# Mixture layers: gated values kept in PSUM, weighing moved to the vector engine, weight sums to pool

## The edit

The gated values no longer go to SBUF: `gate_first` and `gate_second` write to the PSUM banks, the vector engine weighs them there (`weigh`), and the high and low parts are read from there. Pool, which weighed before, now makes the weight sums, which the vector engine made. The down products of a tile are done two tiles later instead of one, and the seven products come in another order. Three tiles instead of two are plain. The x sums are made after the gates of the second tile instead of ahead of the routing, and their low parts on the vector engine instead of pool.

```diff
+FIRST = 3
...
-        ROUNDS = NT // 2 - 1
+        ROUNDS = NT // 2 - 3
...
-                    m3(t)
-                    down(t - 1, 1, 1)
+                    return last
...
+                def tile(t):
+
+                    bank = p_a[slot(t, 2)]
+                    wait(pe, up_lo_ready, t, 1, 1)
+                    if t == 3:
+                        pe.wait_ge(silu_done, 6)
+                    else:
+                        wait(pe, hid_lo_done, t, 2, -2)
+                    product(t, bank, A11, X11, True, m1_done)
+                    down(t + (-2), 1, 0)
+                    down(t + (-2), 0, 0)
+                    wait(pe, gated_done, t, 2, -1)
+                    product(t, p_cc, S3, T3, True, m7_done)
+                    wait(pe, m1_copied, t, 1, 1 - FIRST)
+                    product(t, bank, R2, P2, False, m6_done)
+                    down(t + (-2), 1, 1)
+                    if t == 3:
+                        pe.wait_ge(gated_done, 6)
+                    else:
+                        wait(pe, hid_lo_done, t, 2, -1)
+                    product(t, p_b, A12, X21, True, m2_done)
+                    wait(pe, u2_copied, t, 1, 1 - FIRST)
+                    product(t, bank, S1, T1, False, m5_done)
+                    down(t + (-2), 0, 1).then_inc(down_done, 1)
+                    wait(pe, m7_copied, t, 1, 1 - FIRST)
+                    product(t, p_cc, A22, P4, False, m4_done)
+                    wait(pe, c22_done, t, 1, 1 - FIRST)
+                    product(t, bank, S4, X22, False, m3_done)
...
+                gate_up(2, 0)
+                gate_up(2, 1)
                 pe.wait_ge(x_sum_lo_ready, 4)
-                with pe.Fori(0, ROUNDS - 1) as g:
+                tile(FIRST)
+                with pe.Fori(0, ROUNDS) as g:
                     for r in range(2):
-                        tile(Step(g, r + 2, 2))
+                        tile(Step(g, r + FIRST + 1, 2))
                 tile(NT - 2)
-                last_tile(NT - 1)
-                for c in range(2):
-                    for o in range(NK):
-                        down(NT - 1, c, o, stop=True)
+                tile(NT - 1)
+                last_down(NT - 2)
+                last_down(NT - 1)
...
                     if width == SUMS:
-                        wait(act, summed, t, 1, -1)
+                        wait(act, summed, t, 1, 1 - FIRST)
                     else:
-                        act.wait_ge(up_loaded[t], 16)
+                        act.wait_ge(up_loaded[t % 2], 16 * (t // 2 + 1))
                     nc.scalar.activation(up_hi[slot(t, 2)][:, 0:width], w_up[slot(t, 2)][:, 0:width],
...
                 def split_down(t):
                     act.wait_ge(down_loaded[slot(t, 2)], uses(t, 2) * 16 + 16)
-                    wait(act, down_done, t, 2, -1)
+                    wait(act, down_done, t, 1, -1)
                     nc.scalar.activation(down_hi[slot(t, 2)][:], w_down[slot(t, 2)][:],
                                          ACT.Copy).then_inc(down_hi_ready, 1)
...
 
                 def silu_second(t):
-                    wait(act, m3_done, t, 1, -1)
-                    nc.scalar.activation(act_g[1][:], p_a[slot(t, 2)][:], ACT.Silu, scale=-1.0).then_inc(silu_done, 1)
+                    bank = p_a[slot(t, 2)]
+                    wait(act, m3_done, t, 1, 1 - FIRST)
+                    nc.scalar.activation(bank[:], bank[:], ACT.Silu, scale=-1.0).then_inc(silu_done, 1)
 
...
                 def high(t, c):
 
                     wait(act, hid_done, t, 2, c + 1)
-                    nc.scalar.activation(hid_hi[slot(t, 2)][c][:], hid[c][:], ACT.Copy).then_inc(hid_hi_done, 1)
+                    src = p_a[slot(t, 2)] if c else p_b
+                    nc.scalar.activation(hid_hi[slot(t, 2)][c][:], src[:], ACT.Copy).then_inc(hid_hi_done, 1)
 
                 def tile(t, more=True):
-                    copy_m7(t)
+                    if t == FIRST:
+                        silu(2, 1)
+                    else:
+                        silu_second(t + (-1))
                     copy_m1(t)
+                    if t == FIRST:
+                        early_high(2, 0)
+                    else:
+                        high(t + (-1), 0)
                     if more:
                         split_up(t + 1)
-                    high(t + (-1), 1)
                     copy_u2(t)
+                    copy_m7(t)
+                    if t == FIRST:
+                        early_high(2, 1)
+                    else:
+                        high(t + (-1), 1)
                     silu_first(t)
                     split_down(t)
-                    high(t, 0)
-                    silu_second(t)
...
-                def weigh(t, c):
+                def sum_weights(t):
+
+                    tile_w = w_up[slot(t, 2)]
+                    pool.wait_ge(up_loaded[slot(t, 2)], uses(t, 2) * 16 + 16)
+                    nc.gpsimd.tensor_tensor(blocks(tile_w, S3, 2, 3), blocks(tile_w, A11, 1, 3),
+                                            blocks(tile_w, A21, 1, 3), ALU.subtract).then_inc(differed, 1)
+                    wait(pool, differed, t, 1, 1 - FIRST)
+                    nc.gpsimd.tensor_tensor(blocks(tile_w, R2, 2, 2), blocks(tile_w, S3, 0, 2),
+                                            blocks(tile_w, A22, V - A22, 2), ALU.add).then_inc(summed, 1)
+
+                def early_weigh(t, c):
                     if c == 0:
-                        pool.wait_ge(coef_loaded[slot(t, 2)], uses(t, 2) * 32 + 32)
-                    wait(pool, gated_done, t, 2, c + 1)
-                    nc.gpsimd.tensor_tensor(hid[c][:], gated[c][:], coef[slot(t, 2)][:, c * 512:(c + 1) * 512],
+                        pool.wait_ge(coef_loaded[t % 2], t // 2 * 32 + 32)
+                    pool.wait_ge(gated_done, 2 * t + c + 1)
+                    nc.gpsimd.tensor_tensor(hid[c][:], gated[c][:], coef[t % 2][:, c * 512:(c + 1) * 512],
                                             ALU.mult).then_inc(hid_done, 1)
 
-                def tile(t, more=True):
-                    weigh(t + (-1), 1)
-                    if more:
-                        split_up(t + 1)
-                    weigh(t, 0)
-                    split_down(t)
+                def tile(t):
+                    sum_weights(t + 1)
+                    split_down(t + (-1))
+                    split_up(t + 1)
 
...
                 split_down(1)
-                weigh(1, 0)
-                with pool.Fori(0, ROUNDS - 1) as g:
+                split_up(2, UP)
+                early_weigh(1, 0)
+                early_weigh(1, 1)
+                sum_weights(3)
+                split_up(3)
+                early_weigh(2, 0)
+                early_weigh(2, 1)
+                tile(FIRST)
+                with pool.Fori(0, ROUNDS) as g:
                     for r in range(2):
-                        tile(Step(g, r + 2, 2))
+                        tile(Step(g, r + FIRST + 1, 2))
                 tile(NT - 2)
-                tile(NT - 1, more=False)
-                weigh(NT - 1, 1)
+                split_down(NT - 2)
+                split_down(NT - 1)
...
-                def sum_weights(t):
-
-                    tile_w = w_up[slot(t, 2)]
-                    dve.wait_ge(up_loaded[slot(t, 2)], uses(t, 2) * 16 + 16)
-                    nc.vector.tensor_tensor(blocks(tile_w, S3, 2, 3), blocks(tile_w, A11, 1, 3),
-                                            blocks(tile_w, A21, 1, 3), ALU.subtract).then_inc(differed, 1)
-                    wait(dve, differed, t, 1, -1)
-                    nc.vector.tensor_tensor(blocks(tile_w, R2, 2, 2), blocks(tile_w, S3, 0, 2),
-                                            blocks(tile_w, A22, V - A22, 2), ALU.add).then_inc(summed, 1)
...
                 def add_c22(t):
-                    wait(dve, m5_done, t, 1, -1)
-                    wait(dve, m7_copied, t, 1, -1)
-                    nc.vector.tensor_tensor(p_b[:], p_a[slot(t, 2)][:], m7_copy, ALU.add).then_inc(c22_done, 1)
+                    wait(dve, m5_done, t, 1, 1 - FIRST)
+                    wait(dve, m7_copied, t, 1, 1 - FIRST)
+                    nc.vector.tensor_tensor(gated[1][:], p_a[slot(t, 2)][:], m7_copy, ALU.add).then_inc(c22_done, 1)
 
                 def gate_first(t):
                     wait(dve, silu_done, t, 2, 1)
-                    wait(dve, c21_done, t, 1, -1)
-                    nc.vector.tensor_tensor(gated[0][:], act_g[0][:], p_cc[:], ALU.mult).then_inc(gated_done, 1)
+                    wait(dve, c21_done, t, 1, 1 - FIRST)
+                    nc.vector.tensor_tensor(p_b[:], p_cc[:], act_g[0][:], ALU.mult).then_inc(gated_done, 1)
 
                 def gate_second(t):
+                    bank = p_a[slot(t, 2)]
                     wait(dve, silu_done, t, 2, 2)
-                    wait(dve, c22_done, t, 1, -1)
-                    nc.vector.scalar_tensor_tensor(gated[1][:], p_b[:], -1.0, act_g[1][:], ALU.mult,
```

(176 more changed lines are left out.)

8 lines of the change are left out of this document (2 added, 6 removed).

## The computation

```python
shared = _silu_and_mul(x @ shared_gate_up_w.T) @ shared_down_w.T
shared = shared * jax.nn.sigmoid(x @ sgate_w.T)
routing_weights = jax.nn.softmax((x @ gate_w.T).astype(jnp.float32), axis=-1)
topk_w, topk_ids = jax.lax.top_k(routing_weights, TOP_K)
def body(acc, ew):
    w13_e, w2_e, e = ew
    coef = jnp.sum(jnp.where(topk_ids == e, topk_w, 0.0), axis=-1)
    h = _silu_and_mul(x @ w13_e.T)
    return acc + (h @ w2_e.T).astype(jnp.float32) * coef[:, None], None
```

## Where the time went without the edit

| what | value |
|---|---|
| median of three runs | 1404.29 us |
| profiled execution | 1406.09 us, span 1404.3 us |
| TensorE matmuls | 1125.2 us busy, 80% of the span |
| vector engine | 1032.7 us, 74% |
| scalar engine | 773.2 us, 55% |
| pool engine | 604.0 us, 43% |
| granted TensorE clock, mean | 0.921 of full |

### Its profile

How to read it: one execution, slowest core, us unless ns; L and a number is a source line. 1 busy time by engine, 2 the same in 40 slices (tenths; PEclk the granted TensorE clock), 3 DMA queues, 4 the chain that set the end, 5 groups by cost and what they waited for, 6 DMA issues and landing times. The chain is left out here.

```text
span 1404.3 us, 20549 instructions
## 1 busy us (share of the span) xinstructions
PE 1125.2 (80%) x6763; PEld 755.1 (54%) x6764; DVE 1032.7 (74%) x1750; ACT 773.2 (55%) x1238; POOL 604.0 (43%) x599
## 2 busy tenths in 40 slices
PE   5989334897988869996788888888667778888887
PEld 3545213543766645555666666666334556666665
DVE  5678576614788767878888888887669758888885
ACT  4567575596455536774355555555554445555553
POOL 5146400002556521233566666665220156666664
PEclk9789756899899998997999999999989799999999
DMA  5752300583233225412222342331100113233322
GB/s 166 234 178 87 122 21 19 135 222 106 60 92 101 63 85 159 137 44 62 83 96 91 101 159 89 101 103 63 20 8 2 38 59 101 89 97 101 97 90 64
DMA packets 76890, 131.46 MB, mean 94 GB/s; under 512 B 10523, under 2 KB 43995, under 8 KB 76310
## 3 DMA queue, kind: packets, MB, share of 16 engines
q1 hardware_dynamic: 73414, 123.11, 29.2%
q10 hardware_dynamic: 3120, 5.64, 1.2%
q0 software_dynamic: 288, 1.84, 0.4%
HBM read 114.51 MB, written 15.45 MB: 93 GB/s over the span
## 5 line engine op out<-in xcount | busy, mean ns | idle before, releaser
L1656 POOL TENSOR_TENSOR f_hid<-f_gated,f_coef 128x512 f32<-128x512 f32 x152 | 212.4, 1398 | 265.5 <-DVE f_gated L1722 155.1
L1732 DVE TENSOR_TENSOR f_hid_lo<-f_hid,f_hid_hi 128x512 fp32r<-128x512 f32 x152 | 206.9, 1362 | 118.5 <-ACT f_hid_hi L1567 118.3
L1567 ACT ACTIVATE f_hid_hi<-f_hid 128x512 fp32r<-128x512 f32 x152 | 96.4, 634 | 329.5 <-POOL f_hid L1656 329.3
L828 ACT ACTIVATE a_probs<-a_p_sc 128x1024 f32<-128x1024 f32 x192 | 189.2, 1022 | 28.3 <-PE a_p_sc L730 20.4
L1638 POOL TENSOR_TENSOR f_up_lo<-f_w_up,f_up_hi 128x1024 fp32r<-128x1024 f32 (+1 forms) x76 | 186.3, 2451 | 27.2 <-DVE all_xn L183 20.1
L959 DVE TENSOR_REDUCE a_maxes<-a_p_max 128x2 f32<-128x512 f32 x256 | 160.2, 682 | 43.3 <-PE a_p_max L697 42.8
L1413 PE MATMUL f_p_y<-f_hid_hi,f_down_hi 128*128 128x512 f32 x292 | 128.3, 440 | 71.4 <-DVE f_hid_lo L1732 71.4
L1372 PE MATMUL f_p_g<-f_x_hi,f_up_hi 128*128 128x512 f32 x280 | 117.6, 420 | 23.5 <-DVE f_p_u L1717 23.5
L730 PE MATMUL a_p_sc<-a_q,a_k 75*128 75x256 bf16 (+1 forms) x768 | 118.0, 282 | 10.8 <-ACT a_probs L828 4.7
L1413 PEld LDWEIGHTS f_p_y<-f_hid_hi,f_down_hi 128*128 128x128 f32 x292 | 55.0, 188 | 126.3 <-DVE f_hid_lo L1732 108.6
L1413 PE MATMUL f_p_y<-f_hid_hi,f_down_lo 128*128 128x512 f32 x292 | 115.8, 396 | 0.0
(11 more groups left out here) (339 smaller groups left out, 2298.3 us busy)
## 6 DMA issues: line engine op xcount, KB each, us to landing
f_coef<-coef SPq DMA_DIRECT2D x49, 512.0 KB, 3.6
f_w_up<-in_w SPq DMA_DIRECT2D x76, 256.0 KB, 2.6
a_q<-q_parts SPq DMA_DIRECT2D x48, 288.0 KB
f_w_down<-in_w SPq DMA_DIRECT2D x76, 128.0 KB, 2.0
a_k<-k_plain SPq DMA_DIRECT2D x96, 96.0 KB
outs<-a_out SPq DMA_DIRECT2D x48, 128.0 KB, 1.8
a_whole<-outs SPq DMA_DIRECT2D x48, 128.0 KB, 2.6
q_parts<-a_q_part SPq DMA_DIRECT2D x48, 96.0 KB, 3.6
```

What stands on the lines that cost most here:

```text
L828: nc.scalar.activation(probs[b % 2][:, 2 * pair:2 * pair + 2, :, :].rearrange("p h t d -> p h (t d)"), p_sc[pair % 2][:], ACT.Exp, scale=s ...
L1567: nc.scalar.activation(hid_hi[slot(t, 2)][c][:], hid[c][:], ACT.Copy).then_inc(hid_hi_done, 1)
L1656: nc.gpsimd.tensor_tensor(hid[c][:], gated[c][:], coef[slot(t, 2)][:, c * 512:(c + 1) * 512], ALU.mult).then_inc(hid_done, 1)
L1732: nc.vector.tensor_tensor(hid_lo[slot(t, 2)][c][:], hid[c][:], hid_hi[slot(t, 2)][c][:], ALU.subtract).then_inc(hid_lo_done, 1)
```

## A guess before measuring

The prediction took the vector and pool engines' round to bound the old kernel and TensorE the changed one, at 8.0 us a tile. 1.45 us less in 67 tiles is 97 us; 1404 less 97 is about 1307 us, range 1288 to 1338.

## On the chip

Run time went down by 9.7%.

The changed kernel took 1267.6 us (median of 4 runs, 1263.66 to 1273.45), against 1403.22 us before in the same comparison. The ratio is 0.903, with a 95% interval of 0.896 to 0.909.

A forecast was written before the change was run, and what follows sets the result against it.

The forecast's parts named there:

- The round over vector engine and pool: In every old tile, TensorE waits for the low part and a late vector-engine sum: 26 us idle in 200 us.
- Moved operations would take 0.69 us on PSUM: Weighings, 1.41 us each on pool, and the low part, 1.49 us, fall to about 0.69 us on the vector engine.
- the fear that PSUM operations stretch to 1.2 us beside pool: Nine vector operations make 10.8 us a tile; 67 tiles cost 91 us more, 1495 us; slower by over 1%: chance 0.04.
- The weight sums leave the vector engine: Pool makes both sums, estimated 1.1 and 0.7 us; the vector engine's tile becomes nine operations, 6.2 us.
- A steady tile at 8.0 us: Steady seven-product tile bound by TensorE at 8.0 us instead of 9.44: 1.45 us less in 67 tiles, 97 us.
- its floor, 7.6 us: TensorE's 33 matmuls of a tile, started back to back 0.23 us apart, need 7.6 us.
- The routing part and the third plain tile as nothing in sum: Three matmuls more per mixture for the third plain tile, and x sums moved off the routing chain: nothing in sum.

## Afterwards

### Why the prediction was right in direction and its time too high

**Main cause.** The change made TensorE the pace of the mixtures: a seven-product tile of 33 matmuls went from 9.44 to 7.47 us in the steady stretch, with TensorE's idle time going from 26 us in 200 to nothing. What did it is above all the new division of work (weighing on the vector engine in PSUM, weight sums on pool). With the new division in the old order of products and down products the kernel took 1312.6 us, 93 us less than the kernel before beside it. With the new order and the old division it took 1382.3 us, 21 us less. With both it took 1267.6 us, 136 us less. Both mixed kernels also have the third plain tile and the late x sums, which save 10 to 12 us at the starts of the mixtures in each of the three kernels, so sums of the whole times count these twice. The mean tile over all mixtures leaves them out: 9.59 us before, 8.28 with the division alone, 9.40 with the order alone and 7.57 with both. For 64 tiles these are 84, 12 and 129 us, so about 33 us come only when both are there.

**The round over vector engine and pool bound the kernel before, not TensorE: right.** The old kernel with 4 of 33 matmuls of each tile left out (low part of the down weights by the high hidden values) took 9.45 us for each of the 7 tiles, of 20 in the steady stretch of the second mixture, in which the granted TensorE clock stayed full, as with all 33. The new kernel with the same matmuls left out fell by 55 us, to 1212.2 us: it is bound by matmul work, and none of the loops through its PSUM banks holds TensorE, which was busy for all of 150 us.

**Moved operations would take 0.69 us on PSUM: right, and the reason is now seen.** The low part of the hidden values (the subtraction that makes it) fell from 1.49 to 0.69 us. Its 1.49 was a mean of two kinds. In the old kernel's timeline of pool and then of the vector engine:

```profile
706.21 2.58 POOL L1638 TENSOR_TENSOR f_up_lo<-f_w_up,f_up_hi 128x1024 fp32r<-128x1024 f32 x1
```
```profile
703.34 0.69 DVE L1732 TENSOR_TENSOR f_hid_lo<-f_hid,f_hid_hi 128x512 fp32r<-128x512 f32 x1 [1.45 <-ACT f_hid_hi L1567]
...
707.06 2.28 DVE L1732 TENSOR_TENSOR f_hid_lo<-f_hid,f_hid_hi 128x512 fp32r<-128x512 f32 x1
```

The second began during pool's split and ended 0.55 us after it: it waited the split out. The Trainium skill, "SBUF — State Buffer", section "SBUF: two separate sides", says that a vector operation with two SBUF inputs and a pool operation that reads SBUF exclude each other over a shared port pair, for the whole instruction; this trace agrees. Between 700 and 900 us all 21 low parts that began inside pool's split took 2.3 us and ended 0.55 us after it, and the other 21 took 0.69 us. In the new kernel the same subtraction (the last row) has one input in PSUM, and it and other vector operations start during an operation of pool without being held:

```profile
763.59 2.41 POOL L1636 TENSOR_TENSOR f_up_lo<-f_w_up,f_up_hi 128x1024 fp32r<-128x1024 f32 x1 [2.58 <-ACT f_up_hi L1506]
...
765.07 0.70 DVE L1707 TENSOR_TENSOR f_p_u<-f_p_u,f_x_t 128x512 f32<-128x512 f32 x1 [1.17 <-PE f_p_u L1373]
...
765.75 0.69 DVE L1717 TENSOR_TENSOR f_gated<-f_p_g,f_x_t 128x512 f32<-128x512 f32 x1
...
765.95 1.03 POOL L1648 TENSOR_TENSOR f_w_up<-f_w_up 128x384 f32<-128x384 f32 x1
...
766.36 0.68 DVE L1742 TENSOR_TENSOR f_hid_lo<-f_p_g,f_hid_hi 128x512 fp32r<-128x512 f32 x1
```

Each of the vector engine's nine operations of a tile took 0.68 to 0.70 us from 700 to 850 us in the new kernel, and five of the nine began inside an operation of pool. So the fear that PSUM operations stretch to 1.2 us beside pool (1495 us in all) did not come true.

**The weight sums leave the vector engine: right, and worth more than their old durations say.** With the sums alone put back on the vector engine the kernel took 1348.1 us, 80 us more. They had taken 1.96 us a tile before and took 3.03 us there, because the first of them waited out pool's split. With the weighing alone put back on pool, its operands in SBUF again, it took 1314.9 us, 47 us more, with pool busy 94% of the time.

**A steady tile at 8.0 us: this step failed.** The prediction named TensorE as the new bound and 33 matmuls 0.23 us apart as its floor, 7.6 us, and then put 0.4 us on top without a reason. Even the lower end of its range, 1288 us, stands for a tile of 7.7 us, above its own floor. The runs showed no such 0.4 us: the tile took 7.47 us with TensorE never idle, and the start distance without gaps was 0.226 us. Over 67 tiles the 0.4 us are 27 us and the finer start distance 9 us; with a tile of 7.47 us the prediction's own sum gives 1272 us.

**The routing part and the third plain tile as nothing in sum: mis-sized.** Together they saved 12 us in three mixtures: the start of a mixture grew by 5.5 us with the third plain tile in it, and a seven-product tile of the old loop, 9.59 us, went. In the traces the 39 us that the prediction missed are these 12 us, plus 32 us in the tiles (129 us for 64 of them, turns of the loop included, where 97 were forecast for 67), less 5 us that the rest of the span grew.

### What to carry to other kernels

Where a round over several engines holds TensorE below its matmul count, work out the load of every engine and the longest chain; if both are clearly under TensorE's back-to-back time, forecast that time itself. Load alone is not enough: with the new division in the old order no engine was busy all the time (TensorE 144.8 us of 150), and a tile still took 8.05 us. Moving one of two SBUF operands of the vector engine to PSUM pays when pool works beside it, since the operation no longer waits for pool's. Price an operation that is moved onto the vector engine with what pool does at that moment, not by its duration at its old place.

### What the runs showed of the hardware that was not expected

Less matmul work can cost time. The old kernel with 4 of the 33 matmuls of each tile left out took 1449.7 us, 46 us more than with all of them. Its granted TensorE clock (the third number from the end of a row) was 0.89 in two loop stretches where it had been 1.00:

```profile
700.00:900.00 200.00, 164.57 (x569) 116.80 (x568) 160.68 (x177) 99.74 (x176) 117.12 (x79) 0.89 0.32 102
1160.00:1380.00 220.00, 178.72 (x626) 127.42 (x625) 168.42 (x192) 109.14 (x191) 126.61 (x86) 0.89 0.29 89
```

In microsecond steps it moved between the two levels, 2.4 GHz and 1.2 GHz (1.00 and 0.50). In one of these tiles it fell at about 746.4 us, after TensorE had done only four matmuls between 743.0 and 745.9 us, and it was full again at about 749.8 us, after matmuls without a gap. At the full clock a tile took 9.45 us, and with such a fall in it 10.4 to 10.6 us. The kernel with the new order and the old division was busy for 122.3 us of 150, the same 82% as the 164.6 us of 200 here, at a granted clock of 1.00; no run shows what sets the two apart.
